# Packed copies for the path counts of a time-warping kernel, and path units one block behind their row sums

### What is the reference?

```python
D = sqrt(max(aa + bb - 2 * a @ b.T, 0))            # a: ctx, b: layernorm(x)
R[i, j] = D[i, j] + min(R[i-1, j], R[i, j-1], R[i-1, j-1])
# the path is traced back from the last cell to (0, 0)
expanded = zeros.at[j_idx].add(ctx[i_idx] * valid)
x = x + expanded                                    # for each of 4 batches
xr, xk = token_shift_mix(layernorm(x))
x = x + sigmoid(xr @ W_r.T) * (square(relu(xk @ W_k.T)) @ W_v.T)
```

### Which lines change?

Before, the counts' matmuls read the ring itself (`both[:, 0]`) and a sign copy beside it (`both[:, 1]`), with a row of 34 elements between neighbours of a column. Now ScalarE copies the high byte of a block's ring rows as numbers into `hist`, two buffers of 32 columns by 64 steps, with the steps of a column side by side; the matmuls read those, each column once for both sums, after one more matmul that adds an offset of 36 to the second sum. Both sums are rounded in one pass. VectorE waits for the copy of the block two before (`hist_ready`) at a block's first step, and no longer for the counts of the block before near a block's end (`ring_free`). The ring's rows are written at their own index instead of one below.

A stage's units move from its own block and the three after it to the four blocks after it (block 1 has the last two early units). TensorE does a block's unit ahead of a stage's row sums, and ScalarE builds the first unit's masks at the end of the stage's block. In the tail the first group of each batch waits for the early sums of that batch, and the first normalisation for those of all.

```diff
-UNIT_AT = {STAGE_BLOCK[u // B] - u % B: u for u in range(EARLY)}
+UNITS_AT = {}
+for _u in range(EARLY):
+    UNITS_AT.setdefault(max(STAGE_BLOCK[_u // B] - 1 - _u % B, 1), []).append(_u)
...
-        both = part(reg_b, 22720, 2 * pitch, "p (q t w) -> p q t w", FP16, q=2, t=RING)
-        left = both[:, 1]
+        ring_bytes = part(reg_b, 22720, pitch, "p (t w z) -> p t w z", U8, t=RING, w=W + 2)[:, :, :, 1]
+        hist = part(reg_b, 22720 + pitch, W * TB, "p (a w t) -> p a w t", FP16, a=2, w=W)
+        beside = part(reg_b, 22720 + pitch + W * TB, TB, "p (q t) -> p q t", FP16, q=2)
...
                 if i >= 2:
                     act.wait_ge(cnt_in_psum, i - 1)
-                if k % 2:
-                    act.activation(left[:, at:at + n, 1:W + 1], ring[:, at - 1:at - 1 + n, 1:W + 1], ACT.Sign)\
-                       .then_inc(left_ready, 1)
-                else:
-                    act.activation(left[:, 0:1, 1:W + 1], ring[:, RING - 1:RING, 1:W + 1], ACT.Sign)
-                    act.activation(left[:, 1:n, 1:W + 1], ring[:, 0:n - 1, 1:W + 1], ACT.Sign).then_inc(left_ready, 1)
+                act.activation(hist[:, k % 2, :, 0:n].rearrange("p w t -> p t w"), ring_bytes[:, at:at + n, 1:W + 1],
+                               ACT.Copy).then_inc(hist_ready, 1)
                 act.wait_ge(cnt_in_psum, i + 1)
...
-                if k in UNIT_AT:
-                    u = UNIT_AT[k]
-                    if u % B == 0:
-                        act.wait_ge(path_in_psum, 1 + u // B)
-                        after(act.activation(path[:, :, :, :], ps[4][:, 0:2 * UC * B]
-                                             .rearrange("p (q i b) -> p q i b", q=2, i=UC), ACT.Copy))
-                        if u:
-                            act.wait_ge(early_in_psum, JT * (u - 1))
-                        for step in range(3 * UC):
-                            path_part(u, step // 3, step % 3)
+                for u in UNITS_AT.get(k, ()):
                     if u % B < B - 1 and u:
                         act.wait_ge(early_in_psum, JT * u)
                     for m in range(JT):
                         take_early(u, m)
                         if u % B < B - 1 and m < 3 * UC:
                             path_part(u + 1, m // 3, m % 3)
+                if k in STAGE_BLOCK[:-1]:
+                    stage = STAGE_BLOCK.index(k)
+                    act.wait_ge(path_in_psum, 1 + stage)
+                    after(act.activation(path[:, :, :, :], ps[4][:, 0:2 * UC * B]
+                                         .rearrange("p (q i b) -> p q i b", q=2, i=UC), ACT.Copy))
+                    if stage:
+                        act.wait_ge(early_in_psum, JT * (B * stage - 1))
+                    for step in range(3 * UC):
+                        path_part(B * stage, step // 3, step % 3)
...
-                pe.wait_ge(left_ready, i + 1)
+                pe.wait_ge(hist_ready, i + 1)
                 if i >= 2:
-                    pe.wait_ge(cnt_rounded, 2 * (i - 1))
+                    pe.wait_ge(cnt_rounded, i - 1)
+                sums = ps[k % 2][:, 0:2 * n].rearrange("p (q t) -> p q t", q=2)
+                pe.matmul(sums, identb[:, :], beside[:, :, 0:n], start=True, stop=False)
                 for j in range(W):
-                    last = pe.matmul(ps[k % 2][:, 0:2 * n].rearrange("p (q t) -> p q t", q=2), identb[:, :],
-                                     both[:, :, at:at + n, 1 + j], start=(j == 0), stop=(j == W - 1))
+                    last = pe.matmul(sums, identb[:, :], hist[:, k % 2, j, 0:n].unsqueeze(1).broadcast_to([P, 2, n]),
+                                     start=False, stop=(j == W - 1))
                 last.then_inc(cnt_in_psum, 1)
-                pe.wait_ge(cnt_in_psum, i + 1)
-                pe.sem_inc(ring_free, 1)
+                for u in UNITS_AT.get(k, ()):
+                    early_expand(u)
+                if k in UNITS_AT:
+                    busy(22, 5)
                 if k in STAGE_BLOCK:
                     busy(18, 5)
                     row_counts(STAGE_BLOCK.index(k))
                     busy(14, 5)
-                if k in UNIT_AT:
-                    early_expand(UNIT_AT[k])
-                    busy(22, 5)
...
-                if t % TB == 3 and k < NBLK - 1:
-                    dve.wait_ge(ring_free, NBLK - 1 - k)
-                dve.tensor_tensor_scan(ring_out[:, (t - 1) % RING, 1:W + 2], choice[:, t % RING, :],
-                                       ring[:, t % RING, 1:W + 2], ring[:, t % RING, 0:1],
+                if t % TB == TB - 1 and k < NBLK - 2:
+                    dve.wait_ge(hist_ready, NBLK - 2 - k)
+                dve.tensor_tensor_scan(ring_out[:, t % RING, 1:W + 2], choice[:, t % RING, :],
+                                       ring[:, (t + 1) % RING, 1:W + 2], ring[:, (t + 1) % RING, 0:1],
                                        ALU.max, ALU.mult).then_inc(dve_step, 1)
```

More of the change, by code:

```diff
@@ L9 @@
 FP8E4 = mybir.dt.float8e4
+U8 = mybir.dt.uint8
 FP32R = mybir.dt.float32r
@@ L31 @@
 GAIN = 2.0**113
-INSIDE = 2.0**15
+INSIDE, BESIDE = 120, 36
 SPREAD, DIAG, UP = 2.0**-96, 2.0**-116, 2.0**-100
@@ L142, in dtw_ffn_kernel @@
         padm = sb("padm", [P, NT - N], BF16)
-        cmid = sb("cmid", [P, TB])
+        cmid = sb("cmid", [P, 2, TB])
         cnt = sb("cnt", [P, 2, 2, TB])
@@ L246, in dtw_ffn_kernel @@
         bwd_block = sem("bwd_block")
-        left_ready = sem("left_ready")
-        ring_free = sem("ring_free")
+        hist_ready = sem("hist_ready")
         cnt_in_psum = sem("cnt_in_psum")
@@ L415, in _ @@
                     load_choice(k - 2)
-                sp.wait_ge(cnt_rounded, 2 * (i + 1))
+                sp.wait_ge(cnt_rounded, i + 1)
                 sp.dma_start(cnt_h[:, :, TB * k:TB * k + LEN[k]], cnt[:, k % 2, :, 0:LEN[k]])\
@@ L425, in _ @@
                     for b in range(B):
-                        src = bass.AP(cnt_scr.tensor, SEG * b * NT + SKEW * (SEG - 1) + P * STAGES[stage],
-                                      [[NT - SKEW, SEG], [P * NT, 2], [1, P * UC]])
+                        src = bass.AP(cnt_scr.tensor, SEG * b * NT + SKEW * (SEG - 1) + P * STAGES[stage] + 1,
+                                      [[NT - SKEW, SEG], [P * NT - 1, 2], [1, P * UC]])
                         sp.dma_start(cun[SEG * b:SEG * b + SEG], src).then_inc(cun_loaded, 16)
@@ L488, in _ @@
             after(pool.memset(part(reg_b, 22720, 2 * pitch), 0.0))
-            r = (NT - 1) % RING
+            after(pool.memset(beside[:, 1], BESIDE))
+            r = NT % RING
             after(pool.memset(ring[:, r, 1:W + 2], GAIN))
@@ L732, in _ @@
                 act.wait_ge(cnt_in_psum, i + 1)
                 if i:
-                    act.wait_ge(cnt_rounded, 2 * i)
-                act.activation(cmid[:, 0:n], ps[k % 2][:, 0:n], ACT.Identity, bias=magic[:, 0:1], scale=1.0 / INSIDE)\
-                   .then_inc(cnt_taken, 1)
+                    act.wait_ge(cnt_rounded, i)
+                act.activation(cmid[:, :, 0:n], ps[k % 2][:, 0:2 * n].rearrange("p (q t) -> p q t", q=2), ACT.Identity,
+                               bias=magic[:, 0:1], scale=1.0 / INSIDE).then_inc(cnt_taken, 1)
@@ L737, in _ @@
                 if i >= 2:
                     act.wait_ge(cnt_written[k % 2], 16 * (i // 2))
-                act.activation(cnt[:, k % 2, 1, 0:n], ps[k % 2][:, n:2 * n], ACT.Copy).then_inc(cnt_rounded, 1)
                 act.wait_ge(cnt_taken, i + 1)
-                act.activation(cnt[:, k % 2, 0, 0:n], cmid[:, 0:n], ACT.Identity, bias=magic[:, 1:2])\
-                   .then_inc(cnt_rounded, 1)
-                if k in UNIT_AT:
-                    u = UNIT_AT[k]
-                    if u % B == 0:
-                        act.wait_ge(path_in_psum, 1 + u // B)
-                        after(act.activation(path[:, :, :, :], ps[4][:, 0:2 * UC * B]
-                                             .rearrange("p (q i b) -> p q i b", q=2, i=UC), ACT.Copy))
-                        if u:
-                            act.wait_ge(early_in_psum, JT * (u - 1))
-                        for step in range(3 * UC):
-                            path_part(u, step // 3, step % 3)
+                act.activation(cnt[:, k % 2, :, 0:n], cmid[:, :, 0:n], ACT.Identity, bias=magic[:, 1:2])\
+                    .then_inc(cnt_rounded, 1)
@@ L1010, in _ @@
             every = slice(None)
-            pe.wait_ge(cnt_rounded, 2 * NBLK)
+            pe.wait_ge(cnt_rounded, NBLK)
             pe.wait_ge(early_taken, JT * EARLY)
@@ L1163, in _ @@
                     dve.sem_inc(bwd_block, 1)
-                if t % TB == 3 and k < NBLK - 1:
-                    dve.wait_ge(ring_free, NBLK - 1 - k)
-                dve.tensor_tensor_scan(ring_out[:, (t - 1) % RING, 1:W + 2], choice[:, t % RING, :],
-                                       ring[:, t % RING, 1:W + 2], ring[:, t % RING, 0:1],
+                if t % TB == TB - 1 and k < NBLK - 2:
```

(12 more changed lines are left out.)

### Where does the old version spend its time?

The page is one execution under the profiler, slowest core; times in us unless marked ns, Lnnn a source line. Parts: engine busy times, 40 slices in busy tenths (PEclk is TensorE's granted clock), DMA queues, the critical chain, the costliest instruction groups (busy, mean ns, idle before and its releaser), DMA issues.

```text
span 1487.8 us, 21239 instructions
## 1 busy us (share of the span) xinstructions
PE 1085.4 (73%) x4573; PEld 705.7 (47%) x4590; DVE 1273.2 (86%) x9613; ACT 598.6 (40%) x926; POOL 181.9 (12%) x191
## 2 busy tenths in 40 slices
PE   6879999846634434430223799899899899999998
PEld 4663343312211113330112456455465688888887
DVE  6689999999999999999999979779582688687673
ACT  4334544334233332210011455544562355555553
POOL 4000000000000000000000011001001234443342
PEclk9888999987867666565555778878878999999999
DMA  8337654546569887463201177477467001010001
GB/s 304 41 44 131 149 131 93 114 72 122 77 159 219 233 226 158 72 179 114 77 20 32 39 178 165 98 175 177 91 149 163 1 29 58 29 58 29 22 22 43
DMA packets 199105, 159.67 MB, mean 107 GB/s; under 512 B 149152, under 2 KB 154272, under 8 KB 195904
## 3 DMA queue, kind: packets, MB, share of 16 engines
q1 hardware_dynamic: 171728, 73.61, 24.0%
q0 software_dynamic: 8048, 42.49, 12.4%
q10 hardware_dynamic: 19200, 42.21, 8.5%
HBM read 80.84 MB, written 52.28 MB: 89 GB/s over the span
## 4 chain that ended last, share of the span: by engine, by line
DVE 51%; PE 33%; ACT 10%; issue 4%; DMA 1%; SPq 0%; POOL 0%; ACTq 0%; POOLq 0%; DVEq 0%
DVE rrow L1130 18%; PE ps L1006 16%; DVE rrow L1126 10%; PE ps L963 6%; DVE reg_b L1134 4%; DVE reg_b L1138 4%; DVE reg_b L1167 4%; DVE mrow L1123 4%; PE ps L951 4%; DVE reg_b L1171 3%; PE ps L988 2%; ACT slot L711 2%; ACT work L707 2%; ACT work L709 2%; PE ps L829 1%
## 5 line engine op out<-in xcount | busy, mean ns | idle before, releaser
L1167 DVE TENSOR_TENSOR_SCAN reg_b<-reg_b 128x33 fp8e4<-128x33 bf16 x1120 | 324.8, 290 | 55.8 <-PEq L967 53.7
L1130 DVE TENSOR_TENSOR_SCAN rrow<-mrow,rrow,reg_b 128x33 f32<-128x33 f32 x1120 | 320.2, 286 | 0.0
L872 PE MATMUL ps<-reg_a,reg_b 128*128 128x512 f32 x448 | 214.2, 622 | 17.1 <-ACT reg_b L613 16.3
L963 PE MATMUL ps<-reg_b,identb 128*128 128x128 f16 (+1 forms) x576 | 129.8, 399 | 130.9 <-ACT reg_b L727 82.8
L1123 DVE TENSOR_TENSOR mrow<-rrow 128x32 f32<-128x32 f32 x1120 | 216.1, 193 | 0.6
L1171 DVE STREAM_SHUFFLE reg_b<-reg_b 128x1 bf16<-128x1 bf16 x1120 | 169.6, 151 | 0.1
L1126 DVE STREAM_SHUFFLE rrow<-rrow 128x1 f32<-128x1 f32 x1120 | 169.4, 151 | 0.2 <-issue 0.2
L963 PEld LDWEIGHTS ps<-reg_b,identb 128*128 128x128 f16 x576 | 67.8, 120 | 192.0 <-issue 51.1
L872 PEld LDWEIGHTS ps<-reg_a,reg_b 128*128 128x128 f32 x448 | 83.8, 197 | 113.8 <-issue 97.9
L626 ACT ACTIVATE reg_b<-reg_b,magic 128x2048 bf16<-128x2048 f16 (+1 forms) x18 | 35.2, 1958 | 216.1 <-DVEq L1122 201.3
L951 PE MATMUL ps<-slot 128*128 128x512 f32 x384 | 112.3, 460 | 12.3 <-ACT slot L711 9.6
(11 more groups left out here) (158 smaller groups left out, 2155.7 us busy)
## 6 DMA issues: line engine op xcount, KB each, us to landing
reg_b<-in_ctx SPq DMA_DIRECT2D x16, 1024.0 KB, 8.8
d_scratch<-reg_b ACTq DMA_DIRECT2D x64, 256.0 KB, 4.7
part_scratch<-halves ACTq DMA_DIRECT2D x32, 512.0 KB, 5.8
slot<-part_scratch POOLq DMA_DIRECT2D x16, 1024.0 KB, 10.0
reg_b<-d_scratch SPq DMA_DIRECT2D x56, 256.0 KB, 7.6
reg_a<-etmp POOLq DMA_DIRECT2D x12, 1024.0 KB, 7.1
reg_a<-reg_b POOLq DMA_DIRECT2D x12, 1024.0 KB, 8.0
choice_scratch<-reg_b ACTq DMA_DIRECT2D x16, 528.0 KB, 5.5
```

What stands on the lines that cost most here:

```text
L872: pe.matmul(ps[q % 4][:, :], ctxT[n % 2][:, k, P * b:P * b + P], xnT[:, k, N * b + C * h:N * b + C * h + C], start=(k == 0), stop=False)
L963: last = pe.matmul(ps[k % 2][:, 0:2 * n].rearrange("p (q t) -> p q t", q=2), identb[:, :], both[:, :, at:at + n, 1 + j], start=(j == 0), s ...
L1130: dve.tensor_tensor_scan(rrow[:, r, 1:W + 2], mrow[:, r, :], dring[:, k % 2, t % TB, :], rrow[:, r, 0:1], ALU.min, ALU.add).then_inc(dve_s ...
L1167: dve.tensor_tensor_scan(ring_out[:, (t - 1) % RING, 1:W + 2], choice[:, t % RING, :], ring[:, t % RING, 1:W + 2], ring[:, t % RING, 0:1], ...
```

### What were the times without the change?

| what | us |
|---|---|
| time, median of 3 (1489.8 to 1492.48) | 1491.64 |
| the profiled execution's own time | 1489.5 |
| its span on the core | 1487.8 |
| VectorE busy in the span | 1273.2 (86%) |
| TensorE busy in the span | 1085.4 (73%) |
| ScalarE busy in the span | 598.6 (40%) |

### What was predicted before the run?

A TensorE and ScalarE chain was taken to bound the blocks; at 18.3 us it falls below VectorE's 20.84. Block 0's counts come near 1092 to 1096 us against 1140.10, tail unchanged: gain about 48 us, 1444 us, range 1430 to 1470.

### What happened to the run time?

The kernel now needs 2.2% more time.

| | before | after |
|---|---|---|
| time, median | 1490.76 us (4 runs) | 1524.51 us (1522.03 to 1526.53, 4 runs) |
| the profiled execution's own time | 1489.5 us | 1523.2 us |
| its span | 1487.8 us | 1521.5 us |
| ScalarE busy | 598.6 us | 728.6 us |
| TensorE busy | 1085.4 us | 990.3 us |

After over before is 1.0224, with a 95% interval of 1.0204 to 1.0245: the change makes the kernel 34 us slower.

A forecast was written before the change was run, and what follows sets the result against it.

The forecast's parts named there:

- the copy at 1.9 us: ScalarE's copy ahead of each block's counts: taken at about 1.9 us, the sign copy's time as read before the change.
- The sum: A normal block's chain over ScalarE and TensorE: 1.9 + 3 + 13.4 = 18.3 us, below VectorE's own 20.84 us.
- what bounds the scans: Backward scans: VectorE's 53.7 us wait belongs to a TensorE and ScalarE chain; four blocks take 105.8 us instead of 83.4.
- 13.4 us for a unit: ScalarE's work on a unit's evictions and path parts in each block: about 13.4 us.
- the counts: TensorE's count matmuls per block: the strided read sets their 7.41 us, not the clock; packed, 3 us for 33.
- VectorE runs free: Backward scans: VectorE should hardly wait, at 20.84 us a block, and delivers block 0 at 1074 us.
- the 1057 us: Start of block 1's counts on TensorE, some 4 us late, with two units following.
- 31 us: A stage's block: 1.9 + 3 + 9 (unit) + 9 (fillers) + 1 + 7.5 = 31 us, about 10 us late.
- 1092 to 1096 us: Start of block 0's counts on TensorE, after block 1's two units, against 1140.10 us before.
- the later units: In a stage's block, the row sums' round trip hides behind the unit; block 1's two units also finish 4 us sooner.
- The named danger: Idle TensorE: clock falls from 0.78 to 0.5, units and fillers nearly double, kernel near 1510 us; slower given 0.07.

### Why was the prediction wrong?

The prediction was 1444 us, faster; the kernel took 1524.5 us. The main cause: ScalarE's packed copy writes neighbouring elements 128 bytes apart and takes 9.32 us for 2048 elements a partition, where the sign copy took 1.9 us. With the same copy made in the other order, reading 68 bytes apart and writing in order, it took 3.83 us and the kernel 1454.6 us, so this order alone cost 70 us and turned a gain of 36 us into a loss of 34 us. With a copy that reads and writes in order, still by single bytes, it took 1.91 us: the scattered write is what costs.

**The step that failed: the copy at 1.9 us.** The sum took the duration of the old sign copy for the new one (1.9 + 3 + 13.4 = 18.3 us a block), although the new one turns rows into columns. It priced the strided read that the change took away from TensorE, 232 ns for 128 columns, and gave no price to the same turning on the engine that it moved to. With 9.3 us in its place a block takes more than 25 us, over VectorE's own 20.84 us, and 25.4 us is what the trace shows. In the stretch from block 12 to block 0, 13 copies stand on the chain: about 13 x 7.4 = 96 us more, of which the shorter counts give back 13 x 3.7 = 48 us and shorter units some of the rest (estimates from the two traces). The end of this chain, the last row sums, moved by 33.5 us, and the span by 33.7 us.

The page "SBUF — State Buffer" of the Trainium skill, section "Door 1: The DMA port swizzle", says that accesses which go to a new 16-byte line each time pay a penalty. The runs agree in kind: 1.91 us in order, 3.83 us with reads 68 bytes apart, 9.32 us with writes 128 bytes apart; how much, and that writes cost more than reads here, only the runs show. No copy here had a step between 2 and 68 bytes, so it is not shown that the 16-byte line is the reason. The page "ScalarE: Activation LUTs", section "Step-by-step: what each stage is for", gives one element in 0.833 ns whatever the function. The trace agrees for copies in order: 1.910 us for 2048 elements and 1.056 us for 1024 differ by 0.834 ns an element, beside a fixed part. It differs for the scattered write: 9.32 us and 4.77 us, 4.4 ns an element.

**Right: what bounds the scans.** The blocks behind the scans are paced by ScalarE's copy, TensorE's counts and ScalarE's work on a unit in turn, and not by VectorE. Every wait of TensorE for a block's counts ends on the copy after the change (8.7 us of TensorE idle in a normal block), and VectorE's scans grew their wait from 53.7 to 64.1 us with it.

**Luck in the sum: 13.4 us for a unit.** The prediction took the 13.47 us that ScalarE was busy in one block for its work on a unit, but that row holds the next sign copy too, which the sum counted again. From the end of the counts to the next copy ScalarE was busy 11.58 us in 13.57 us (columns: PE, PEld, DVE, ACT, POOL, granted clock, DMA share, GB/s):

```profile
869.46:883.03 13.57, 13.20 (x50) 9.17 (x52) 13.26 (x123) 11.58 (x18) 0.87 (x1) 0.84 0.55 142
```

So the figure fits the time that passed, with ScalarE's waits for the unit's matmuls in it, and not the work that it was called.

**Right in kind, a little off: the counts.** Forecast 3 us for 33 packed matmuls; 3.3 to 3.7 us were measured where the granted clock was 0.50 to 0.58 (at or near the lower level of 1.2 GHz), and 2.0 us where it was 1.00 (2.4 GHz), in the run with the copy in the other order. That the strided read, and not the clock, set the 7.4 us before was argued from a clock of 0.78 that is the mean of a whole block; over that block's counts alone it was 0.60. The argument holds by other blocks: over the counts alone 0.50 at 802.83 us and 0.78 at 1118.72 us, with the same 7.41 us.

```profile
802.83:810.24 7.41, 7.41 (x32) 3.83 (x32) 7.41 (x70) 0.00 (x0) 0.00 (x0) 0.50 0.13 52
1118.72:1126.13 7.41, 7.41 (x32) 3.69 (x32) 5.72 (x54) 0.00 (x0) 0.04 (x1) 0.78 0.99 218
```

**Right, once the copy is short: VectorE runs free.** In the run with the read scattered, VectorE waited 2.1 us in all and started its last scan at 1075.7 us; the forecast had the scans over at 1074 us. The end was set by the chain behind the scans, as forecast: VectorE then waited 45.9 us for the last row sums. Block 1's counts began at 1075.31 us, 18 us after the 1057 us that the sum had for them: the copy was still 2 us longer than assumed, normal blocks took 20.0 us in the mean (18.0 to 21.1 us) instead of 18.3 us, so they gave back little, and the blocks that also hold a stage's row sums and masks took 32.5 and 33.4 us instead of 31 us. From there to block 0's counts 30.9 us passed, less than the 35 us or more of the sum, so these began at 1106.19 us against a forecast of 1092 to 1096 us. That lateness is about the 10 us between 1454.6 and 1444 us.

**Too much hoped of the later units.** The prediction counted fillers of 9 us ahead of the row sums and still told of the round trip as hidden. With the units moved alone the kernel took 1490.7 us, 1.0 of before (0.9988 to 1.0012): in a stage's block the DMA round trip was exchanged for 8.58 us of fillers in the same place, and the unit that left block 12 (13.5 us shorter) came back in block 1 (12.3 us longer). How much of the fillers' time could be saved was not run.

**The named danger did not come.** The granted clock was to fall from 0.78 to 0.5 with shorter counts. It was 0.83 over four blocks after (0.81 before), though TensorE idled 8.7 us before the counts of a normal block: in three neighbouring blocks it stood at 0.50 to 0.58 in the counts after that idle time, at 0.91 to 1.00 in the unit and the fillers that followed. The kernel did get slower, but by another way than this; that four blocks were to take about 115 us on this path and took 114.1 us is a coincidence.

### What carries over to other kernels?

A layout that one engine reads badly has to be turned somewhere, and the engine that does it pays; price the turning there, from a row with the same stride or, where there is none, from a run of it, before counting what the reader saves. For a copy like this one on ScalarE, turn on the read side and write in order: it took 3.83 us instead of 9.32 us. A chain over two engines in turn is priced as the sum of its links, so a link made longer costs its length in every round, however idle that engine looks on the page (ScalarE was busy 48% of the span after).

### What did the runs show of the hardware?

| ScalarE copy, 2048 elements a partition | us | whole time, ns an element |
|---|---|---|
| in order, bytes 2 apart to fp16 | 1.91 | 0.93 |
| read 68 bytes apart, written in order | 3.83 | 1.87 |
| read in order, written 128 bytes apart | 9.32 | 4.55 |
| read in order, written 132 bytes apart | 9.23 | 4.51 |

The cost of the scattered write doesn't come from sharing the memory with VectorE's scans: the last copy started at 1167.8 us, when VectorE's last scan (started at 1136.0 us) was long over and VectorE waited for the row sums, and it took 9.35 us like the others. It goes with the count of elements: 4.77 us for the first block's 1024.
